# Layer 2's grouped attention: one bank copy moved ahead of four exponentials on ScalarE

## The chip, the cores and the metric

One Trainium2 chip, one of its cores. The metric is the device time of one execution, in microseconds (us); lower is better. The core's engines run beside each other and meet only at semaphores: TensorE (PE: matmuls; PEld: its weight loads), VectorE (DVE), ScalarE (ACT), GpSimd (POOL) and SyncE (SP), which starts transfers.

## The reference, cut to what matters

The kernel computes a decoder of four layers, each with a self-attention, a cross-attention and a mixture of experts, on x of 8 sequences of 128 tokens and 128 features. The change lies in layer 2's self-attention, which has 32 query heads and 16 key and value heads of width 64 (two query heads share a key and a value head), a bias that falls with distance, and a causal mask:

```python
qkv = inputs @ W_qkv                      # inputs: layernorm of x, 128 features
q = ...  # 32 heads of 64
k = ...  # 16 heads of 64, each used by two query heads
v = ...
bias = ALIBI_SLOPES[:, None, None] * rel[None, :, :]
scores = jnp.einsum('bhqd,bhkd->bhqk', q, k) / math.sqrt(HEAD_DIM) + bias[None]
scores = jnp.where(causal[None, None], scores, -jnp.inf)
attn = jax.nn.softmax(scores, axis=-1)
out = jnp.einsum('bhqk,bhkd->bhqd', attn, v)
return out.transpose(0, 2, 1, 3).reshape(B, S, Q_DIM) @ W_out
```

Everything is in float32.

## The kernel before

The program is one launch with an instruction stream per engine, written out by hand; engines wait on counting semaphores, and each engine works through its stream in order. The stages (layer 0's attention to layer 3's experts) follow one another, since each adds to x what the next one reads.

**The stage of the change.** Layer 2's attention runs in two halves (`i` = 0, 1) of four sequences (512 tokens) each. A half has four groups of heads (`GROUPS`), a group eight units (`GU`), so there are 32 units (`UNITS`) in a half and 64 in all. A unit `k` is four heads of one sequence: a tile `a` of 128x512. Units go two by two: the scores of `k` (even) and `k+1` are one block of 16 matmuls (L2460) into banks 0 and 1. "Step k" below is a turn of the loop over `step`; "pair" means an even step and the odd one after it. What happens to unit k:

- its scores: TensorE, L2460, in the even step of its pair
- mask and bias: VectorE, L2534, from the bank into tile `a`; then the row minimum, L2538 (signal `lowest`)
- four exponentials, one for each head: ScalarE, L2509, which wait for `lowest` (signal `exped`)
- one over the sum: VectorE, L2571; the product with it: GpSimd, L2522 (signal `over_sum`)
- the transposes: TensorE, L2442, in step k+3; the copy of the turned probabilities out of their bank: ScalarE, L2502, in step k+3 (signal `probs`)
- the products with the values: TensorE, L2431, in step k+4, which wait for `probs`; their copy out: VectorE, L2561
- the output projection: TensorE, L2417, in step k+5, summed up in bank 7

**The projections in between.** The keys, queries and values of the next group are made while this group's units run: eight parts (`project_part`), one in each of the 24 steps of the first three groups, at the end of TensorE's step. Parts 0 to 5 are one 128x512 matmul (L2382, two instructions in the trace), parts 6 and 7 (values) two of 128x256 (L2386, four instructions). All of them use bank 4, so part n waits until part n-1 has been copied out. Even parts are copied by ScalarE, odd ones by VectorE (`Moved(signal, "AV" * 32)`, `project_part_out`; both show as L341):

```python
elif gg:
    pe.wait_ge(*m.out(n - 1))
```

The order in TensorE's step is: output projection of k-5, values of k-4, transposes of k-3, scores of k and k+1 (even steps only), part `k % 8` of the next group. ScalarE's step before the change is: copy of the probabilities of k-3 (L2502), four exponentials of k (L2509), and in even steps the copy of the part (L341). VectorE's step is: copy of the values' products of k-4, mask and minimum of k, in odd steps the copy of the part, one over the sum of k-1. The last group's eight steps have no part.

Ahead of each half's loop, the eight parts of its first group run from several banks. ScalarE loads the table of its exponential once, at the first L2509 of the first half. SyncE's and GpSimd's transfers have no instruction in this stage's loop.

Of the kernel before, what the change touches and what calls it, by code (L numbers as in the profile page):

```python
# [120 lines left out]
def build_program(nc, d, out):  # L121
    with ExitStack() as ctx:
# [187 lines left out]
        def keep_xnT(eng, who, st, h, bank):  # L310

            eng.wait_ge(*norm[st]["turned"](h + 1))
            copy_out(eng, who, xnT[:, h * BANK:(h + 1) * BANK], banks[bank][:, :]).then_inc(norm[st][f"xn{h}"].sem, 1)
# [25 lines left out]
        def copy_out(eng, who, dst, src):  # L339

            return eng.activation(dst, src, ACT.Copy) if who == "A" else eng.tensor_copy(dst, src)  # L341
# [1979 lines left out]
        GROUPS, GU = NPAIR // KG, 2 * PER  # L2321
# [21 lines left out]
        def projected(i, gg, part):  # L2343

            return 32 * i + 8 * gg + part, banks[FIRST_BANKS[i][part] if gg == 0 else 4]
# [121 lines left out]
        def project_part_out(eng, who, i, gg, part):  # L2467

            g, m = b2g, b2m
            n, bank = projected(i, gg, part)  # L2470
            if m.who[n] != who:
                return
            G0_ = 4 * i + gg
            eng.wait_ge(*m.made(n + 1))
            if part < KG + QG:
                dst, src = (b2["kT"][gg % 2][:, part, :] if part < KG else b2["qT"][gg % 2][:, part - KG, :]), bank[:, :]
                if G0_ >= 2:
                    eng.wait_ge(*g["scored"](GU * (G0_ - 1)))
            else:
                u0 = 2 * (part - KG - QG)  # L2480
                dst, src = b2["v"][gg % 2][:, 4 * u0:4 * u0 + 8, 0:DH], bank[:, :].rearrange("p (a c) -> p a c", c=DH)
                if G0_ >= 2:
                    eng.wait_ge(*g["valued"](GU * (G0_ - 1)))
            copy_out(eng, who, dst, src).then_inc(m.by[who].sem, 1)

        def layer2_attention_act(act):
            g = b2g
            for i in range(2):
                U0 = UNITS * i
                for part in range(8):  # L2490
                    project_part_out(act, "A", i, 0, part)
                if i == 0:
                    keep_xnT(act, "A", "L2_attn", 1, 1)
                for step in range(UNITS + 5):
                    if i == 1:
                        layer2_cross_ahead_act(act, step)
                    k = step - 3
                    if 0 <= k < UNITS:
                        act.wait_ge(*g["probs_turned"](U0 + k + 1))
                        if U0 + k >= 3:  # L2500
                            act.wait_ge(*g["valued"](U0 + k - 2))
                        act.activation(b2["p"][(U0 + k) % 3], banks[2 + k % 2][:, :], ACT.Copy).then_inc(g["probs"].sem, 1)  # L2502
                    k = step
                    if k < UNITS:
                        n = U0 + k
                        act.wait_ge(*g["lowest"](n + 1))
                        for j in range(4):
                            tile = b2["a"][n % 6][:, j * P:(j + 1) * P]
                            o = act.activation(tile, tile, ACT.Exp, bias=b2["mn"][n % 8][:, j:j + 1], scale=-1.0,  # L2509
                                               accum_out=b2["sm"][n % 8][:, j:j + 1])  # L2510
                        o.then_inc(g["exped"].sem, 1)
                        if k // GU + 1 < GROUPS:
                            project_part_out(act, "A", i, k // GU + 1, k % GU)

        def layer2_attention_pool(pool):
            g = b2g
# [112 lines left out]
        def layer2_cross_ahead_act(act, step):  # L2629
            if step == UNITS + 2:  # L2630
                keep_xnT(act, "A", "L2_xattn", 0, 0)
            if step == UNITS + 4:
                act.wait_ge(*weights("L2_xattn"))
                keys_out_act(act, 0)
                keys_out_act(act, 1)
# [755 lines left out]
        @block.scalar  # L3391
        def _(act):
            context = dict(L0_xattn=layer0_context_act)
            for st, work in (("L0_attn", layer0_attention_act), ("L0_xattn", layer0_cross_act),
                             ("L0_ffn", layer0_experts_act), ("L1_attn", layer1_recurrence_act),
                             ("L1_xattn", layer1_cross_act), ("L1_ffn", layer1_experts_act),
                             ("L2_attn", layer2_attention_act), ("L2_xattn", layer2_cross_act),
                             ("L2_ffn", layer2_experts_act), ("L3_attn", layer3_attention_act), ("L3_xattn", layer3_cross_act),
                             ("L3_ffn", layer3_experts_act)):
                if st in context:  # L3400
                    context[st](act)
                if st not in AHEAD:
                    norm_act(act, st)
                if work:
                    work(act)
# [121 lines left out]
```

## Time and profile before

| | us |
|---|---|
| median of 3 runs | 1321.13 (1320.99 to 1324.6) |
| the profiled execution | 1321.3 |
| its span, from the first to the last instruction | 1319.4 |
| around the span | 1.9 |
| TensorE busy with matmuls | 1022.9 (78% of the span) |
| VectorE busy | 774.4 (59%) |
| ScalarE busy | 657.3 (50%) |
| GpSimd busy | 337.7 (26%) |

The engines' shares are means over twelve stages that have different limits. The stage of the change runs from 664 us (its first parts) to about 926 us of the span. In a timeline, a row is a run of like instructions: start, length, engine, line, operation, output and inputs, count, and in brackets how long the engine sat idle before it and what ended that. Starts and lengths are in us. A matmul's end is modelled, so the distances from start to start are the safer figures.

### The profile page before, as it was taken

The numbers are of one execution on the slowest core, as the hardware profiler recorded it, in microseconds if no ns is written. First come the engines' busy times: TensorE is split into PE (matmuls) and PEld (weight loads), VectorE is DVE, ScalarE is ACT, GpSimd is POOL, SyncE is SP. The second block draws the span as 40 slices with busy tenths as digits, with TensorE's granted clock in tenths as the row PEclk, the third lists the DMA queues.
The fourth block names the chain that finished last, engine by engine and source line by source line (L and its number), as shares of the span: only waits on it lengthen the run. The fifth ranks groups of instructions, "written<-read, shape, count | busy, mean of one in ns | idle before, by whom it ended". The sixth has DMA issues, their size and how long they took to land. (4 is left out here: it accounts for less than half of the span.)

```text
span 1319.4 us, 22279 instructions
## 1 busy us (share of the span) xinstructions
PE 1022.9 (78%) x8221; PEld 765.7 (58%) x8221; DVE 774.4 (59%) x1870; ACT 657.3 (50%) x1688; POOL 337.7 (26%) x440
## 2 busy tenths in 40 slices
PE   6267776874997667889988888888679971888998
PEld 4234444453983346679956664566358850456898
DVE  4889995862437358532355555655686766764422
ACT  1168884751656437546446664566113233763443
POOL 2254442842222136200012231224320021111000
PEclk9678988885998768899999999999789995887999
DMA  7200000003562000100000000000212000000000
GB/s 242 80 1 1 1 1 17 1 1 114 152 194 106 0 1 2 57 40 1 1 1 1 1 1 1 1 1 1 108 43 87 1 1 0 1 1 1 1 1 16
DMA packets 31978, 42.46 MB, mean 32 GB/s; under 512 B 7592, under 2 KB 25632, under 8 KB 30592
## 3 DMA queue, kind: packets, MB, share of 16 engines
q1 hardware_dynamic: 30848, 38.95, 9.0%
q0 software_dynamic: 1024, 2.10, 0.5%
q8 instruction: 66, 1.08, 0.4%
q14 instruction: 40, 0.33, 0.1%
HBM read 35.54 MB, written 5.51 MB: 31 GB/s over the span
## 5 line engine op out<-in xcount | busy, mean ns | idle before, releaser
L1287 ACT ACTIVATE arena<-bank,w_L_ffn_b1T 128x512 f32<-128x512 f32 x128 | 86.8, 688 | 100.2 <-PE bank L1229 99.9
L2509 ACT ACTIVATE arena<-arena 128x128 f32<-128x128 f32 x256 | 99.3, 391 | 66.1 <-DVE arena L2538 66.1
L1264 PEld LDWEIGHTS bank<-bufB,arena 128*128 128x128 f32 x1024 | 118.7, 192 | 2.2
L1264 PE MATMUL bank<-bufB,arena 128*128 128x128 f32 x1024 | 119.5, 275 | 0.0
L2522 POOL TENSOR_TENSOR arena<-arena 128x512 f32<-128x512 f32 x64 | 66.7, 1042 | 182.0 <-DVE arena L2571 182.0
L293 POOL TENSOR_TENSOR norm_rstd<-norm_std,minus_half 128x4 f32<-128x4 f32 x24 | 25.5, 1061 | 313.2 <-DVE norm_std L288 313.2
L1324 DVE SCALAR_TENSOR_TENSOR x<-bank,gate_c,x 128x128 f32<-128x128 f32 x128 | 36.0, 344 | 115.7 <-PE bank L1264 115.4
L545 ACT ACTIVATE arena<-arena 128x128 f32<-128x128 f32 x256 | 80.4, 395 | 42.8 <-DVE arena L553 42.8
L1229 PE MATMUL bank<-x_high,w_low 128*128 128x512 f32 x200 | 85.9, 429 | 9.7 <-DVE w_low L1238 7.1
L1229 PE MATMUL bank<-x_high,w_high 128*128 128x512 f32 x200 | 80.9, 404 | 0.0
L1229 PE MATMUL bank<-x_low,w_high 128*128 128x512 f32 x200 | 80.7, 403 | 0.0
L2382 PE MATMUL bank<-xnT,bufA 128*128 128x512 f32 x96 | 52.7, 649 | 22.4 <-ACT arena L341 22.4
L2534 DVE SCALAR_TENSOR_TENSOR arena<-bank,bufA 128x512 f32<-128x512 f32 x64 | 43.9, 685 | 36.2 <-PE bank L2460 36.2
L514 PE MATMUL bank<-arena 128*128 128x512 f32 x64 | 39.6, 712 | 18.9 <-DVE arena L474 18.9
L2834 ACT ACTIVATE arena<-bank 128x512 f32<-128x512 f32 x36 | 21.6, 599 | 61.2 <-PE bank L1229 61.2
L307 PE MATMUL bank<-ident,xc 128*128 128x128 f32 x96 | 21.4, 354 | 39.0 <-DVE xc L299 38.9
L757 POOL TENSOR_TENSOR arena<-arena 128x512 f32<-128x512 f32 x32 | 33.9, 1059 | 64.8 <-DVE arena L876 64.8
L1229 PEld LDWEIGHTS bank<-x_high,w_low 128*128 128x128 f32 x200 | 39.4, 197 | 18.6 <-DVE w_low L1238 7.6
L963 ACT ACTIVATE arena<-bank 128x512 f32<-128x512 f32 x64 | 36.8, 597 | 25.5 <-PE bank L939 25.2
L2502 ACT ACTIVATE arena<-bank 128x512 f32<-128x512 f32 x64 | 37.5, 585 | 23.7 <-PE bank L2442 23.7
L2417 PEld LDWEIGHTS bank<-arena 128*128 128x128 f32 x256 | 36.7, 191 | 21.0 <-issue 13.8
L2431 PE MATMUL bank<-arena 128*64 128x128 f32 x512 | 42.1, 285 | 8.7 <-ACT arena L2502 8.4
(489 smaller groups left out, 2581.5 us busy)
## 6 DMA issues: line engine op xcount, KB each, us to landing
bufB<-in_L_ffn_w SPq DMA_DIRECT2D x28, 256.0 KB, 3.3
bufA<-in_L_ffn_w SPq DMA_DIRECT2D x2, 2048.0 KB, 9.8
bufB<-in_L_ffn_W SPq DMA_DIRECT2D x2, 2048.0 KB, 11.4
bufB<-in_L_ffn_w SPq DMA_DIRECT2D x2, 2048.0 KB, 10.8
bufA<-in_L_ffn_Wgu SPq DMA_DIRECT2D x1, 2304.0 KB, 8.8
bufA<-in_L_attn_Wqkv SPq DMA_DIRECT2D x1, 2048.0 KB, 8.7
rows<-blank SPq DMA_DIRECT2D x2, 960.0 KB, 6.9
results<-arena SPq DMA_DIRECT2D x6, 256.0 KB, 4.1
```

Of the source, the lines that this page charges most:

```text
L514: pe.matmul(banks[k % 2][:, :], qT[:, b * P:(b + 1) * P], m["kM"][k % 4].rearrange("p j t -> p (j t)"), start=True, stop=True).then_inc(s[ ...
L545: m = act.activation(tile[:, j * P:(j + 1) * P], tile[:, j * P:(j + 1) * P], ACT.Exp, bias=low[:, j:j + 1], scale=SCALE)
L963: act.activation(m["p"][n % 4], banks[4 + n % 2][:, :], ACT.Copy).then_inc(s["probs"].sem, 1)
L1229: m = pe.matmul(bank[:, :], a[:, ws], b[:, c], start=n == 0, stop=n == 2)
L1264: i = pe.matmul(bank[:, j * P:(j + 1) * P], h[:, f, j * P:(j + 1) * P], w2[:, u * FF + f * P:u * FF + (f + 1) * P], start=f == 0, stop=f = ...
L1287: act.activation(m["h"][k % 2][:, f, :], banks[f][:, :], ACT.Gelu, bias=b1[:, c:c + 1]).then_inc(g["hidden"].sem, 1)
L2382: o = pe.matmul(bank[:, :], w[:, c * P:(c + 1) * P], xnT[:, i * BANK:(i + 1) * BANK], start=True, stop=True)
L2431: o = pe.matmul(banks[5 + k % 2][64 * t:64 * t + 64, j * P:(j + 1) * P], b2["v"][gg % 2][:, 4 * u + 2 * j + r, :], b2["p"][(U0 + k) % 3][: ...
L2502: act.activation(b2["p"][(U0 + k) % 3], banks[2 + k % 2][:, :], ACT.Copy).then_inc(g["probs"].sem, 1)
L2509: o = act.activation(tile, tile, ACT.Exp, bias=b2["mn"][n % 8][:, j:j + 1], scale=-1.0, accum_out=b2["sm"][n % 8][:, j:j + 1])
L2522: pool.tensor_tensor(tile, tile, bc(b2["rs"][n % 4], 2, P), ALU.mult).then_inc(g["over_sum"].sem, 1)
L2534: dve.scalar_tensor_tensor(tile, banks[r][:, :], -1.0 / np.sqrt(DH).item(), bias[:, h0:h0 + 4, :].rearrange("p h t -> p (h t)"), ALU.mult, ...
```

## The change

In ScalarE's step the copy of the part out of bank 4 moves from behind the four exponentials to ahead of them. It still waits for its part (`m.made`), and the exponentials still wait for `lowest`. Nothing is added or taken away, and no other engine's stream changes.

```diff
                         act.activation(b2["p"][(U0 + k) % 3], banks[2 + k % 2][:, :], ACT.Copy).then_inc(g["probs"].sem, 1)
                     k = step
+                    if k // GU + 1 < GROUPS:
+                        project_part_out(act, "A", i, k // GU + 1, k % GU)
                     if k < UNITS:
                         n = U0 + k
                         act.wait_ge(*g["lowest"](n + 1))
...
                         o.then_inc(g["exped"].sem, 1)
-                        if k // GU + 1 < GROUPS:
-                            project_part_out(act, "A", i, k // GU + 1, k % GU)
```

## Rows read from the trace of the kernel before

**Rows 1.** Page, part 1: busy us (share of the span) xinstructions of each engine.

```profile
PE 1022.9 (78%) x8221; PEld 765.7 (58%) x8221; DVE 774.4 (59%) x1870; ACT 657.3 (50%) x1688; POOL 337.7 (26%) x440
```

**Rows 2.** One line, L341: who waited for it (us, times), the attention's rows.

```profile
  PE bank L2382: 22.4, 18
...
  PE bank L2386: 6.5, 6
```

**Rows 3.** Timeline of TensorE, one pair (units 8 and 9) and the next scores.

```profile
702.24 1.16 PE L2460 MATMUL bank<-arena 64*128 64x128 f32 x16
703.33 1.12 PE L2382 MATMUL bank<-xnT,bufA 128*128 128x512 f32 x2
704.29 0.61 PE L2417 MATMUL bank<-arena 128*128 128x128 f32 x4
704.83 0.66 PE L2431 MATMUL bank<-arena 128*64 128x128 f32 x8
705.42 0.66 PE L2442 MATMUL bank<-ident,arena 128*128 128x128 f32 x4
707.06 1.12 PE L2382 MATMUL bank<-xnT,bufA 128*128 128x512 f32 x2 [0.98 <-ACT arena L341]
708.02 0.61 PE L2417 MATMUL bank<-arena 128*128 128x128 f32 x4
708.56 0.66 PE L2431 MATMUL bank<-arena 128*64 128x128 f32 x8
709.15 0.66 PE L2442 MATMUL bank<-ident,arena 128*128 128x128 f32 x4
709.73 1.16 PE L2460 MATMUL bank<-arena 64*128 64x128 f32 x16
```

**Rows 4.** The same stretch's timeline, VectorE and ScalarE.

```profile
703.43 0.69 DVE L2534 SCALAR_TENSOR_TENSOR arena<-bank,bufA 128x512 f32<-128x512 f32 x1 [1.24 <-PE bank L2460]
704.15 0.69 DVE L2538 TENSOR_REDUCE arena<-arena 128x4 f32<-128x512 f32 x1
...
704.88 0.40 ACT L2509 ACTIVATE arena<-arena 128x128 f32<-128x128 f32 x1 [1.94 <-DVE arena L2538]
...
706.43 0.57 ACT L341 ACTIVATE arena<-bank 128x512 f32<-128x512 f32 x1
...
706.91 0.58 ACT L2502 ACTIVATE arena<-bank 128x512 f32<-128x512 f32 x1
...
708.22 0.69 DVE L341 COPY arena<-bank 128x512 f32<-128x512 f32 x1 [0.94 <-PE bank L2382]
```

**Rows 5.** Timeline of TensorE, a pair of the last group, which has no parts.

```profile
768.21 1.16 PE L2460 MATMUL bank<-arena 64*128 64x128 f32 x16
...
773.04 0.66 PE L2431 MATMUL bank<-arena 128*64 128x128 f32 x8 [1.06 <-ACT arena L2502]
...
774.21 1.16 PE L2460 MATMUL bank<-arena 64*128 64x128 f32 x16
```

**Rows 6.** Timeline, first two pairs of either half: TensorE, and ScalarE's table load.

```profile
672.79 1.28 ACT L2509 ACT_TABLE_LOAD   x1
672.83 1.16 PE L2460 MATMUL bank<-arena 64*128 64x128 f32 x16 [0.69 <-ACT xnT L341]
...
677.64 1.70 PE L2382 MATMUL bank<-xnT,bufA 128*128 128x512 f32 x2 [2.60 <-ACT arena L341]
...
687.24 1.16 PE L2460 MATMUL bank<-arena 64*128 64x128 f32 x16
...
801.53 1.16 PE L2460 MATMUL bank<-arena 64*128 64x128 f32 x16
...
815.07 1.16 PE L2460 MATMUL bank<-arena 64*128 64x128 f32 x16
```

**Rows 7.** Stretches: length, busy PE, PEld, DVE, ACT, POOL; granted clock; DMA share, GB/s.

```profile
679.00:680.00 1.00, 1.00 (x7) 0.73 (x8) 0.62 (x2) 0.13 (x2) 0.00 (x0) 0.50 0.00 0
...
560.00:660.00 100.00, 95.25 (x659) 87.18 (x659) 32.69 (x115) 51.24 (x93) 3.50 (x10) 0.98 0.04 17
```

## The prediction, made before the changed kernel was run

> **What bounds the kernel now.** I read the page first: TensorE is the busiest engine, at 78% of the span, VectorE and ScalarE have far less [rows 1]. That says nothing about this stage, so the next view was the line of the moved copy and who waits for it. L341 stands for all plain bank copies; of its waiters, the two that belong to this loop are L2382 and L2386, TensorE's parts. They sat idle for 22.4 us in 18 waits and 6.5 us in 6, together 28.9 us in 24 waits [rows 2]. There are 24 odd steps with a part in the two halves (12 each), so every odd part waits for ScalarE's copy of the even part before it.
>
> Then I read one pair in the timeline. TensorE puts out the scores at 702.24, the even part at 703.33, goes on to the transposes of 705.42, and then stands still until 707.06: the odd part waits 0.98 us for ScalarE [rows 3]. What ScalarE does meanwhile is in the next rows: the mask starts at 703.43, the minimum at 704.15, the exponentials at 704.88, and only when the four are through, at 706.43, does the copy start; it takes 0.57 us, and TensorE goes on at 707.06, which is 0.63 us after the copy's start [rows 4]. The part had been in its bank since about 704.49, if ScalarE sees a part as soon as VectorE does (VectorE's copy starts at 708.22, 1.16 us after its part's start at 707.06 [rows 3, 4]). So the copy lay ready for 1.94 us behind the exponentials. This closes a ring: scores, mask, minimum, exponentials, copy, odd part, output projection, values, transposes, next scores. One turn is a pair: 709.73 - 702.24 = 7.49 us [rows 3]. TensorE is stopped in each turn, so what this ring gains is gained by the whole kernel: the stages behind it start from its result, and no transfer is waited for in the loop.
>
> **The change part by part.** It moves 24 copies (two halves, 12 even steps); it adds no instruction, no transfer, and no wait that was not there. All times below are from the scores' start (0).
>
> *A settled pair.* The copy starts at 1.09 (even part) + 1.16 = 2.25 instead of 4.19 (706.43). TensorE may start the odd part at 2.25 + 0.63 = 2.88. It isn't there yet: the transposes start at 3.18 and take 0.59 to the next instruction (708.56 to 709.15 to 709.73 shows that distance twice), so it gets to the odd part at 3.77 and no longer waits. TensorE's own work in a pair, from start to start, is 1.09 + 0.96 + 0.54 + 0.59 + 0.59 for the even step and 0.96 + 0.54 + 0.59 + 0.58 for the odd one, in sum 6.44 us [rows 3]. The wait that goes is 7.49 - 6.44 = 1.05 us.
>
> *What stands behind the copy now.* The exponentials of the same unit. Without the copy they start at 704.88 - 702.24 = 2.64. With it they start when ScalarE is free: 2.25 + 0.48 (706.43 to 706.91, copy to the next) = 2.73, so they are 0.09 us late; if nothing of the copy overlapped its follower it would be 2.25 + 0.60, some 0.2 us late. They end at 2.73 + 1.55 (704.88 to 706.43) = 4.28, then comes the copy of the probabilities, 0.39 us earlier than before (706.91 is 4.67), because the part's copy no longer stands between. TensorE can have the values at 4.28 + 0.63 = 4.91; it gets to them at 3.77 + 0.96 + 0.54 = 5.27. The cover is 0.36 us: TensorE itself is the next bound.
>
> *A second reading of that cover.* In the last group, where there is no part, the ring through the probabilities is what stops TensorE (1.06 us at L2431), and one pair takes 774.21 - 768.21 = 6.00 us [rows 5]. That ring with 0.09 to 0.2 us of delay is 6.1 to 6.2 us, below 6.44. Both readings agree that TensorE's work sets the pair. If the full 0.57 us of the copy came on top of the ring, a pair would take 6.57 us, and the gain would be 0.92.
>
> *VectorE and GpSimd.* VectorE copies the odd part at 3.77 + 1.16 = 4.93 until 5.62, and the next even part, at 6.44 + 1.09 = 7.53, needs it: 1.9 us to spare. Scores, transposes and values keep their own waits, which lie earlier than TensorE in this pair. I cost all of them at nothing.
>
> *The first two pairs of a half.* They are not settled. In half 0 they take 687.24 - 672.83 = 14.41 us, in half 1 815.07 - 801.53 = 13.54 [rows 6]. In half 1 the new order is: copy 2.25, exponentials of unit 0 until 4.28 and of unit 1 until 5.83; odd part 2.88, next scores 3.84 and next even part 4.93, seen by ScalarE at 6.09; its copy, then the exponentials of unit 2 from 6.57 to 8.12, the probabilities, the values at 8.75, transposes, next scores at 8.75 + 0.59 + 0.59 = 9.93. That is 3.6 us less. In half 0 the table load of 1.28 us, which ran at 672.79 ahead of the wait [rows 6], stands directly ahead of the first exponential in the stream, so the copy now comes before it: it no longer hides, exponentials of unit 0 from 2.85 + 1.28 = 4.13 to 5.68, and the one-over-the-sum of VectorE and the next mask behind it move too, but the longer way is ScalarE's own: unit 1 until 7.23, copy until 7.71, unit 2 until 9.26, values at 9.89, scores at 11.07: 3.3 us less; 4.5 if the load still hides. Against both: TensorE's clock stood at 0.50, the lower of its two levels (1.2 of 2.4 GHz), at 679 after the idle time that ended at 677.64 [rows 6, 7]. If it falls again, the part and the scores cost about twice; 1.6 us more in each half (the first part's instruction there is 1.70 us long against 1.12 [rows 3, 6], and the scores behind it about 1 us longer). So half 0 gains 1.7 to 4.5, half 1 2.0 to 3.6. I take 3.0 and 2.9, since less idle time makes the fall less likely but does not rule it out.
>
> The Trainium skill (ScalarE: Activation LUTs, What ACT_TABLE_LOAD costs) says that a load also needs a drain, about 1.38 us on top of about 1.28; the row has the 1.28, and the drain can't be told there from the wait for the minimum. By that rule half 0 would gain 1.4 us less, an estimate, and the time would be 1295.8.
>
> *The sum.* 24 pairs have a part; four of them are the starting ones. 20 x 1.05 = 21.0, plus 3.0 and 2.9: 26.9 us. From below: 20 x 0.92 + 1.7 + 2.0 = 22.1. From above: 21.0 + 4.5 + 3.6 = 29.1. It fits the 28.9 us of idle time that can be had at all. The profiled execution is 1321.3 us (span 1319.4 and 1.9 around it), 0.2 above the median of the runs, so the time is 1321.3 - 26.9 = 1294.4, with 1292 to 1299 as the likeliest case's own range.
>
> **The rivals.**
>
> *The exponentials are later than I think, and the wait for the probabilities takes the place of the one removed.* For: in the last group this very wait appears as soon as the parts are gone [rows 5], and the cover is only 0.36 us. Against: the sum above. From there each further 0.1 us in a pair costs 2.0 us. With the ring of 6.00 us delayed by 0.6 to 1.0 us a pair takes 6.6 to 7.0, the gain is 0.9 to 0.5 us in each of 20 pairs, so 18 to 10, and 4 to 2 at the starts: 1299 to 1309.
>
> *Nothing that can be measured.* The idle time moves to another engine's signal that was ready only just before, or a later stage gives it back. Against it: the odd part starts 0.06 us after the copy's end (706.43 + 0.57), so nothing else lies close by accident in all 24 waits; VectorE's copy has 1.9 us to spare. It would be 1318 to 1325.
>
> *Slower: the copy holds up the exponentials.* The copy waits for TensorE's even part, and everything behind it on ScalarE waits along. If a part comes late, the ring of 6.00 us grows by that delay; it passes the old 7.49 when the exponentials are 1.5 us late, so when the part is seen at 3.7 instead of 2.25. The place would be VectorE's copy of the odd part before it, which that part waits for; it would have to slip by 1.9 + 1.4 = 3.3 us. A pair at 8.0 us would give 1321.3 + 24 x 0.5 = 1333. The Trainium skill (TensorE: Matmul & The Clock Gate, Architectural detail) calls ScalarE's queue strictly first in, first out, which is the rule behind this rival; the exponentials, L341 and L2502 stand one behind the other in the rows, as it says.
>
> *More than the sum.* Without any fall of the clock in the first pairs and with the table load still hidden, the time is 1288 to 1292. A denser TensorE could instead be throttled: in layer 1's experts it was busy 95% of 100 us at a granted 0.98 [rows 7], which speaks against that.
>
> **How the numbers follow.** TensorE sets the pair, 1292 to 1299: 0.72. The probabilities' wait, 1299 to 1309: 0.14. More than the sum: 0.06. Nothing: 0.04. Slower: 0.04. About 0.3%, 4 us, is what a measurement of this kernel can tell from no change. So faster 0.92, same 0.04, slower 0.04. The predicted time is 1294.4; the range takes in the upper part of the larger gain and the nearer part of the first rival: 1290 to 1303.
>
> **What would show it.** In the new timeline a settled pair should have 6.4 to 6.5 us from scores to scores, no idle time of L2382 and L2386 in odd steps, ScalarE's L341 at 1.16 us after the even part's start and waiting for it some 1.5 us, and the exponentials 2.7 us after the scores. The pairs of the last group should stay at 6.0 us. The table load should stand behind the first moved copy. I am wrong if L2431 waits for L2502 in pairs that have parts (the first rival), if L2382 still waits in odd steps (the second), or if pairs are longer than 7.5 us (the third).

## The result and the profile after

The changed kernel takes 1292.97 us (median of 8 runs, 1288.16 to 1295.36), the kernel before 1322.32 beside it (8 runs). The medians are 29.4 us apart. The ratio of the means is 0.9769, with a 95% interval from 0.9747 to 0.9791, which is between 27.6 and 33.5 us less. The forecast was 1294.4, a gain of 26.9 us.

The profiled execution of the changed kernel took longer than any of the eight, 1298.12 us (span 1296.2), 23.2 us less than the one before. Inside the stage the difference is larger: from the first part to the last output projection it went from 664.66 to 925.29 us before, 260.63 us, and now goes from 670.81 to 899.46, 228.65 us. The stage gained 32.0 us; the untouched stages around it took 8.8 us more in this execution (6.2 ahead of the stage, 2.6 behind it). That part is told at the end.

One settled pair, TensorE in the timeline of the changed kernel (start, length, engine, line, operation, count, idle time before and what ended it):

```profile
702.55 1.16 PE L2460 MATMUL bank<-arena 64*128 64x128 f32 x16
703.64 1.12 PE L2382 MATMUL bank<-xnT,bufA 128*128 128x512 f32 x2
704.60 0.61 PE L2417 MATMUL bank<-arena 128*128 128x128 f32 x4
705.14 0.66 PE L2431 MATMUL bank<-arena 128*64 128x128 f32 x8
705.73 0.66 PE L2442 MATMUL bank<-ident,arena 128*128 128x128 f32 x4
706.22 1.02 PE L2382 MATMUL bank<-xnT,bufA 128*128 128x512 f32 x2
707.08 0.61 PE L2417 MATMUL bank<-arena 128*128 128x128 f32 x4
707.62 0.66 PE L2431 MATMUL bank<-arena 128*64 128x128 f32 x8
708.21 0.66 PE L2442 MATMUL bank<-ident,arena 128*128 128x128 f32 x4
708.80 1.16 PE L2460 MATMUL bank<-arena 64*128 64x128 f32 x16
```

Against [rows 3] the wait of the second L2382 is gone, and the pair takes 708.80 - 702.55 = 6.25 us instead of 7.49. VectorE and ScalarE in the same stretch (the exponentials are L2511 in this kernel):

```profile
703.74 0.69 DVE L2534 SCALAR_TENSOR_TENSOR arena<-bank,bufA 128x512 f32<-128x512 f32 x1 [1.24 <-PE bank L2460]
704.47 0.69 DVE L2538 TENSOR_REDUCE arena<-arena 128x4 f32<-128x512 f32 x1
...
704.80 0.60 ACT L341 ACTIVATE arena<-bank 128x512 f32<-128x512 f32 x1 [1.30 <-PE bank L2382]
...
705.30 0.39 ACT L2511 ACTIVATE arena<-arena 128x128 f32<-128x128 f32 x1
...
706.84 0.58 ACT L2502 ACTIVATE arena<-bank 128x512 f32<-128x512 f32 x1
```

The order of [rows 4] has turned round: the copy starts 2.25 us after the scores, the exponentials at 2.75 instead of 2.64, and the probabilities' copy at 4.29 instead of 4.67. ScalarE now waits 1.30 us for the part, and TensorE shows no wait. The window view (length; busy PE, PEld, DVE, ACT, POOL; granted clock; DMA share, GB/s) says so for the first two pairs of half 0, its ten settled pairs, and the first two pairs of half 1:

```profile
678.97:690.05 11.08, 8.45 (x57) 4.39 (x57) 7.44 (x14) 8.80 (x35) 3.12 (x3) 1.00 0.00 1
690.05:752.54 62.49, 62.49 (x533) 46.45 (x532) 42.79 (x90) 47.22 (x190) 20.20 (x20) 1.00 0.01 1
791.85:801.90 10.05, 8.29 (x57) 4.38 (x56) 8.81 (x23) 7.50 (x34) 3.12 (x3) 1.00 0.01 2
```

In the ten settled pairs TensorE is busy for all of 62.49 us, 6.25 for each. The same ten pairs in the kernel before, with 9.84 us in which TensorE is not busy, and at the same granted clock of 1.00, so the clock has no share in what they gained:

```profile
687.24:762.22 74.98, 65.14 (x534) 46.72 (x533) 43.74 (x91) 47.47 (x190) 21.28 (x21) 1.00 0.01 1
```

The costliest groups on the page keep only the waits of the first pairs for L2382 (it was 22.4 us in [rows 2]), and L2431 still has its own:

```profile
L2382 PE MATMUL bank<-xnT,bufA 128*128 128x512 f32 x96 | 49.7, 617 | 1.6 <-ACT arena L341 1.6
L2431 PE MATMUL bank<-arena 128*64 128x128 f32 x512 | 42.1, 285 | 10.7 <-ACT arena L2502 10.5
```

The rest for L2382 sits in the first pairs. L2431 waits there too (0.90 and 0.89 us), once in the settled part of half 1 (0.28), and above all, as in [rows 5], in the last group, whose pairs still take 6.00 us (TensorE's timeline):

```profile
758.53 1.16 PE L2460 MATMUL bank<-arena 64*128 64x128 f32 x16
...
763.36 0.66 PE L2431 MATMUL bank<-arena 128*64 128x128 f32 x8 [1.06 <-ACT arena L2502]
...
764.53 1.16 PE L2460 MATMUL bank<-arena 64*128 64x128 f32 x16
```

### The profile page after: what moved, and what is told of

It reads as the page before. It is cut to its first block and busy times, and to the rows that moved or that the text cites. A ratio compares the mean times of both kernels' runs of the same rounds, so it can differ in the third digit from the quotient of the medians.

```text
span 1296.2 us, 22279 instructions
## 1 busy us (share of the span) xinstructions
PE 1019.6 (79%) x8221; PEld 767.0 (59%) x8221; DVE 773.7 (60%) x1870; ACT 657.2 (51%) x1688; POOL 337.0 (26%) x440
## 5 line engine op out<-in xcount | busy, mean ns | idle before, releaser
L2511 ACT ACTIVATE arena<-arena 128x128 f32<-128x128 f32 x256 | 99.2, 390 | 20.0 <-DVE arena L2538 20.0
L2834 ACT ACTIVATE arena<-bank 128x512 f32<-128x512 f32 x36 | 21.6, 599 | 62.8 <-PE bank L1229 61.4
L2382 PE MATMUL bank<-xnT,bufA 128*128 128x512 f32 x96 | 49.7, 617 | 1.6 <-ACT arena L341 1.6
L2431 PE MATMUL bank<-arena 128*64 128x128 f32 x512 | 42.1, 285 | 10.7 <-ACT arena L2502 10.5
L341 ACT ACTIVATE arena<-bank 128x512 f32<-128x512 f32 x36 | 21.5, 596 | 55.8 <-PE bank L2382 37.6
L963 ACT ACTIVATE arena<-bank 128x512 f32<-128x512 f32 x64 | 36.7, 597 | 25.5 <-PE bank L939 25.1
```

Source lines behind the costliest of these rows:

```text
L963: act.activation(m["p"][n % 4], banks[4 + n % 2][:, :], ACT.Copy).then_inc(s["probs"].sem, 1)
L2382: o = pe.matmul(bank[:, :], w[:, c * P:(c + 1) * P], xnT[:, i * BANK:(i + 1) * BANK], start=True, stop=True)
L2431: o = pe.matmul(banks[5 + k % 2][64 * t:64 * t + 64, j * P:(j + 1) * P], b2["v"][gg % 2][:, 4 * u + 2 * j + r, :], b2["p"][(U0 + k) % 3][: ...
```

## The experiments

"Pair" is the distance between two blocks of scores in the settled part of half 0; "stage" is from the first part to the last output projection. The changed kernel has 6.25 and 228.65 us. The edits are shown against the changed kernel. Ratios are to the kernel before, timed beside each run on the same chip: 1324.45 us for the first four runs, 1321.43 for the last three.

**How early is early enough: the copy behind the first exponential.**

```diff
-                    if k // GU + 1 < GROUPS:
-                        project_part_out(act, "A", i, k // GU + 1, k % GU)
...
                         for j in range(4):
+                            if j == 1 and k // GU + 1 < GROUPS:
+                                project_part_out(act, "A", i, k // GU + 1, k % GU)
```

> The copy of the part stands behind the first of the unit's four exponentials instead of ahead of all. Theory (TensorE sets a settled pair at 6.25 us, with 0.15 us of cover over the wait for the probabilities): the copy starts at 2.64 + 0.39 = 3.03 us after the scores, the odd part could start at 3.66, just as TensorE gets to it, so it does not wait; but the copy now stands whole between the exponentials, which end at 4.67 instead of 4.28, so the values can start at 5.30 and TensorE is there at 5.07: a wait of 0.23 us at L2431, a pair of 6.48 us. With 20 settled pairs (4.6 us) and about 1 us in each half's first pairs: some 6.5 us slower than the changed kernel, 1299. Rival (any place that frees the bank before TensorE asks for it is as good): 6.25 us, 1292.5.

1296.57 us, ratio 0.9793 (0.9769 to 0.9818). Pair 6.48 us, stage 234.51, 5.9 us longer than the changed kernel's. The time alone can't separate the two kernels (the intervals overlap), the trace can. One pair of TensorE, with ScalarE's two copies:

```profile
711.58 1.16 PE L2460 MATMUL bank<-arena 64*128 64x128 f32 x16
...
714.62 0.58 ACT L341 ACTIVATE arena<-bank 128x512 f32<-128x512 f32 x1
...
715.25 1.12 PE L2382 MATMUL bank<-xnT,bufA 128*128 128x512 f32 x2
...
716.21 0.61 PE L2417 MATMUL bank<-arena 128*128 128x128 f32 x4
...
716.25 0.57 ACT L2502 ACTIVATE arena<-bank 128x512 f32<-128x512 f32 x1
...
716.88 0.66 PE L2431 MATMUL bank<-arena 128*64 128x128 f32 x8
...
718.05 1.16 PE L2460 MATMUL bank<-arena 64*128 64x128 f32 x16
```

The odd part starts 3.67 us after the scores, as early as in the changed kernel, but the output projection follows it after 0.96 us and not 0.86 (715.25 to 716.21). The values start 5.30 after them, 0.63 us behind the start of the probabilities' copy, where the changed kernel has them at 5.07. So a copy that frees the bank in time is not as good: it stands in the ring through the probabilities. The cover was 0.15 us, and 0.23 us are lost in a settled pair, as expected to the hundredth; by these rows, 0.10 of that would be lost to the later output projection alone. The stage as a whole lost less than the 6.5 us that were expected: the first two pairs of half 0 take 11.20 us, 0.12 more than in the changed kernel and not 1 us more.

**The copy behind the second exponential** (as above with `j == 2`).

> The copy stands behind the second exponential. Theory: it starts at 2.64 + 0.77 = 3.41 us after the scores, the odd part at 4.04, where TensorE is there at 3.67. If a part that has waited costs only its wait, the pair is 6.25 + 0.37 = 6.62 us; if waiting also costs the weight load that otherwise runs ahead (0.96 instead of 0.86 us from the part to the output projection), it is 4.04 + 0.96 + 0.54 + 0.59 + 0.58 = 6.71. L2431 does not wait, L2382 waits about 0.3 us in odd steps. About 8 to 12 us slower than the changed kernel: 1300 to 1304. Rival (the gain comes from the exponentials being split or from TensorE's clock, not from the ring): no steady step with the place of the copy.

1302.99 us, ratio 0.9846 (0.982 to 0.9873), pair 6.73 us, stage 241.73, 13.1 us longer. TensorE in one pair:

```profile
712.51 1.16 PE L2460 MATMUL bank<-arena 64*128 64x128 f32 x16
...
716.57 1.12 PE L2382 MATMUL bank<-xnT,bufA 128*128 128x512 f32 x2 [0.21 <-ACT arena L341]
717.53 0.61 PE L2417 MATMUL bank<-arena 128*128 128x128 f32 x4
...
719.24 1.16 PE L2460 MATMUL bank<-arena 64*128 64x128 f32 x16
```

The odd part waits again, it is 0.96 us from it to the output projection (717.53) and not the changed kernel's 0.86, and the pair is 6.73, by the dearer of the two readings (6.71). The four places of the copy give 6.25, 6.48, 6.73 and, at the end, 7.49 us. The odd part's recorded wait is 0.21 us where about 0.3 was expected. The stage is 1 us above the range that was expected: the first two pairs of half 1 took 13.03 us, where the granted clock averaged 0.90 and 0.85, and the changed kernel has 10.05 at 1.00.

**What a wait at the head of the queue costs: the copy ahead of the probabilities too.**

```diff
+                    if step // GU + 1 < GROUPS:
+                        project_part_out(act, "A", i, step // GU + 1, step % GU)
                     k = step - 3
                     if 0 <= k < UNITS:
                         act.wait_ge(*g["probs_turned"](U0 + k + 1))
...
                     k = step
-                    if k // GU + 1 < GROUPS:
-                        project_part_out(act, "A", i, k // GU + 1, k % GU)
```

> The copy of the part stands ahead of the copy of the probabilities of unit k-3 as well. This is the head-of-line price by itself: in even steps L2502 can't start until the part is in its bank. Theory: the copy at 2.25 us after the scores, the probabilities at 2.73, the values in the odd step at 3.36 where TensorE is there at 2.59: a wait of 0.77 us at L2431 in odd steps, a pair of 7.02 us; 20 pairs x 0.77 = 15 us slower than the changed kernel, 1308. Still faster than the kernel before. Rival (ScalarE has room, so being early never costs): 1292.5.

1303.94 us, ratio 0.9865 (0.9838 to 0.9893), pair 7.05 us, stage 243.88, 15.2 us longer. Timeline of one such place (the probabilities' copy is L2504 here):

```profile
711.62 0.60 ACT L341 ACTIVATE arena<-bank 128x512 f32<-128x512 f32 x1 [1.78 <-PE bank L2382]
712.11 0.59 ACT L2504 ACTIVATE arena<-bank 128x512 f32<-128x512 f32 x1
...
712.75 0.66 PE L2431 MATMUL bank<-arena 128*64 128x128 f32 x8 [0.73 <-ACT arena L2504]
```

The probabilities lay ready behind a copy that waited 1.78 us for its part, and TensorE waits 0.73 us for them in this pair, where 0.77 was expected; the settled pairs are 0.80 us longer than the changed kernel's. The stage lost what was expected (15 us), the time as a whole less: 1308 had been forecast. This is the mechanism of the slower rival, at a smaller price: the place decides, not that the copy is early. The Trainium skill's strict order of ScalarE's queue (TensorE: Matmul & The Clock Gate, Architectural detail) is what the row shows: a finished input did not get past a waiting instruction.

**Is it TensorE alone: VectorE copies every part of the loop.**

```diff
-        b2m = Moved(signal, "AV" * 32)
+        b2m = Moved(signal, ("AV" * 4 + "V" * 24) * 2)
```

> VectorE copies all eight parts of the loop, ScalarE none. Theory (TensorE alone sets a settled pair): 6.25 us as in the changed kernel, since VectorE copies the even part from 2.62 to 3.31 us and TensorE asks for it at 3.67; the time within 0.3% of the changed kernel, 1292. Rival (ScalarE or its copy still sets part of the pair): the pair is shorter than 6.25. Rival (VectorE, with two copies, two masks and two minima in a pair, becomes the bound): longer than 6.25, with L2382 waiting for VectorE's L341 or the exponentials later.

1292.51 us, ratio 0.9774 (0.9755 to 0.9793), pair 6.25 us, stage 228.11. TensorE and VectorE in one pair:

```profile
711.41 1.16 PE L2460 MATMUL bank<-arena 64*128 64x128 f32 x16
...
713.93 0.68 DVE L341 COPY arena<-bank 128x512 f32<-128x512 f32 x1
...
715.08 1.02 PE L2382 MATMUL bank<-xnT,bufA 128*128 128x512 f32 x2
...
717.65 1.16 PE L2460 MATMUL bank<-arena 64*128 64x128 f32 x16
```

Another engine, another order, and the same 6.24 to 6.25 us; TensorE is busy for all of the 62.50 us of the ten settled pairs (686.41 to 748.91). Which engine makes the copy no longer matters to a settled pair.

**The same idea where a wait is left: the last group.** The changed kernel, with the probabilities' copy of every second unit moved between the exponentials of the last group (`probabilities_out` holds the wait and the copy of L2502):

```diff
+            def early(k):
+                return k % 2 == 0 and (GROUPS - 1) * GU <= k + 2 < UNITS
...
                     k = step - 3
-                    if 0 <= k < UNITS:
...
+                    if 0 <= k < UNITS and not early(k):
+                        probabilities_out(U0 + k, k)
...
                         for j in range(4):
+                            if j == 1 and early(k - 2):
+                                probabilities_out(n - 2, k - 2)
```

> The changed kernel, with the same idea applied where its ring still stops TensorE: in the last group's even steps ScalarE copies the probabilities of unit k-2 behind the first of unit k's four exponentials, instead of at the start of the next step. The wait of L2431 there is 1.05 us in four pairs of each half, 8.4 us in all. Theory (the ring through the exponentials sets these pairs): the copy starts at about 3.03 us after the scores, the values at 3.66, about where TensorE is there; the pair falls from 6.00 to 5.0 to 5.2 us (TensorE's own work is 4.95; the probabilities of k-3 may add 0.1 to 0.2), 6 to 8 us faster than the changed kernel: 1285 to 1287. Settled pairs with parts stay at 6.25. Rival (the transposes or the exponentials end these pairs whatever the copy's place): 6.00, 1292.5.

1283.93 us, ratio 0.9716 (0.969 to 0.9742); the changed kernel beside it on the same chip 1288.56, ratio 0.9752 (0.9725 to 0.9779). The time lies 1 us below the 1285 to 1287 that were expected, and the intervals of the two kernels overlap; the stage shows the gain, with 222.12 us, 6.5 less. TensorE in one pair of the last group (the copy is L2496 here):

```profile
755.66 1.16 PE L2460 MATMUL bank<-arena 64*128 64x128 f32 x16
...
757.63 0.66 PE L2431 MATMUL bank<-arena 128*64 128x128 f32 x8 [0.17 <-ACT arena L2496]
...
759.57 0.66 PE L2431 MATMUL bank<-arena 128*64 128x128 f32 x8
...
760.74 1.16 PE L2460 MATMUL bank<-arena 64*128 64x128 f32 x16
```

The pair is 5.08 us instead of 6.00; of the wait of 1.06 us, 0.17 is left, and it has gone to the other L2431, that of the odd step's unit k-3.

**The table load out of the way.** The kernel of the last experiment, with one exponential of zeros into a scratch column at the head of ScalarE's stage:

```diff
+            act.wait_ge(*constants(1))
+            act.activation(warm[:, :], blank[:, 0:1], ACT.Exp).then_inc(*act_step.next())
             for i in range(2):
```

> The same, and one exponential of a 128x1 column of zeros into a scratch tile that nothing reads, at the head of ScalarE's stage, so that the table load is done while ScalarE waits for the first parts. Theory (the load, now behind the first moved copy, delays the first exponentials of half 0): the first two pairs of half 0 take 10.0 us as in half 1 instead of 11.1, about 1 us faster than without; in the time it can't be told from no change. Rival (the load costs nothing there): 11.1.

1280.07 us, ratio 0.9702 (0.9676 to 0.9729), the lowest median of all; stage 221.09 us, 1.03 less than in the last experiment. The first two pairs of half 0 take 10.05 us instead of 11.08, so the exposed load cost 1.03. In the time alone this step can't be told from no change. ScalarE's timeline in this kernel:

```profile
661.54 1.28 ACT L2500 ACT_TABLE_LOAD   x1
662.84 0.20 ACT L2500 ACTIVATE warm<-blank 128x1 f32<-128x1 f32 x1
```

**The changed kernel once more**, for this comparison on one chip.

> The changed kernel as it is, beside the other two on one chip, so that they can be compared directly: 1292.5, settled pairs at 6.25 us, last group's at 6.00.

1288.56 us, 4 us below the 1292.5 that were expected, with the kernel before lower on this chip too. In the trace it repeats itself: pairs of 6.25 and 6.00 us, and again a stage of 228.65.

## Why the prediction came out, point by point

- *The ring through the copy stops TensorE, and it ends when the copy moves.* Right. L2382 does not wait in settled pairs, the copy starts 2.25 us after the scores (forecast 2.25), and behind the second exponential L2382 waits again (6.73 us). Behind the first one it is the ring through the probabilities that sets the pair (6.48).
- *TensorE itself is the next bound.* Right in half 0: it is busy for 62.49 of 62.49 us, and the pair does not change when VectorE makes the copies. In half 1 it is busy for 62.83 of 63.99 us. One pair there, at 808.15, takes 7.75 us (9.05 before): VectorE centres rows for the next stage ahead of its copy of the values' products, after 2.12 us of waiting for GpSimd, and TensorE waits 0.88 us for that copy and 0.28 for L2502. So the sign that was set for the first rival, a wait of L2431 for L2502 in pairs with parts, did show, in this pair and in the first pairs of each half; it did not in the other 19 settled pairs.
- *The settled pair at 6.44 us, a gain of 1.05.* The term that was mis-sized: it measured 6.25 and 1.24. The sum took 0.59 us from the transposes to the odd part, but the rows that it names have scores behind the transposes; with a part behind them it is 0.49 (705.73 to 706.22). And it took 0.96 from the odd part to the output projection, from a part that had waited or that follows the scores; without a wait it is 0.86. In TensorE's weight loads, first before and then after, the odd part's load starts with its matmul at 707.06 where it has waited, and runs ahead of its matmul of 706.22 where not:

```profile
707.06 0.30 PEld L2382 LDWEIGHTS bank<-xnT,bufA 128*128 128x128 f32 x2 [1.22 <-ACT arena L341]
```

```profile
706.12 0.30 PEld L2382 LDWEIGHTS bank<-xnT,bufA 128*128 128x128 f32 x2
```

  Twenty pairs by 0.19 are 3.8 of the 5.1 us by which the stage gained more than the 26.9 that were forecast; the first pairs are another 0.9. The 28.9 us of recorded idle time, which the prediction took for all that can be had, were no ceiling: the stage gained 32.0.
- *The cover of 0.36 us.* Too large by the same 0.2: TensorE reaches the values at 5.07 us and not at 5.27, and the probabilities can be had at 4.92. The cover is 0.15; it held, and the experiment with the first exponential shows the wait for the probabilities as soon as they come 0.38 us later (716.25 is 4.67 us after the scores): 0.23 us a pair.
- *The first two pairs, 11.07 and 9.93 us if the clock holds.* Measured 11.08 and 10.05, at a granted clock of 1.00. The 0.12 us in half 1 are a distance again: the sum took 0.96 from the odd part to the next scores, and it is 1.06 (794.75 to 795.81). Before, the clock averaged 0.88 and 0.87 in these pairs; the fall of [rows 7] did not come back, so the discounted 3.0 and 2.9 us were 3.3 and 3.5. How much of that the clock gave is not separated. ScalarE's timeline of the changed kernel shows the table load behind the first moved copy, as forecast:

```profile
681.22 0.60 ACT L341 ACTIVATE arena<-bank 128x512 f32<-128x512 f32 x1 [2.31 <-PE bank L2382]
...
681.84 1.28 ACT L2511 ACT_TABLE_LOAD   x1
...
683.13 0.40 ACT L2511 ACTIVATE arena<-arena 128x128 f32<-128x128 f32 x1
```

  The Trainium skill's further 1.38 us of drain (ScalarE: Activation LUTs, What ACT_TABLE_LOAD costs) does not show: the load starts 0.02 us after the end of the copy (681.22 + 0.60), and the exponential 1.29 us after the load's start; with the load out of the way, 662.84 follows 661.54 by 1.30. The measurement decides: the exposed load cost 1.03 us.
- *No loss elsewhere.* Right in the stage: the last group's pairs stay at 6.00 us. The predicted time lies 1.4 us from the median, nearer than the sum deserves: its gain of 26.9 us is below the interval of the measured one, 27.6 to 33.5, and the kernel before, at 1322.32, stood 1.0 us above the 1321.3 that the gain was taken from. The two errors partly cancel, which is luck.

## What to carry to other kernels

An engine that works in order holds a bank as long as whatever stands ahead of its copy: put the copy where the producer's next step needs it, behind nothing that takes long, and behind what is ready sooner. That place can be found by writing down for each place which ring is then the longest; here one place too late costs 0.23 us a pair, one place too early 0.80. When a wait goes from an engine that then is the bound, its own work must be summed from rows that did not wait and that have the same neighbours: here a wait also kept TensorE from loading ahead, and the distance behind the transposes depends on what follows them.

## What the runs showed of the hardware

- A matmul that waits for its bank loses more than the wait: its weight load starts late too, and the next group follows later. Here the load starts with its matmul and not 0.1 us ahead of it (707.06 before, 706.12 for 706.22 after), and from the matmul to the next group it is 0.96 us instead of 0.86, in each pair.
- A table load stands directly ahead of the first instruction that needs it, behind all that is ahead of that in the program: at 672.79 in the wait for the minimum before, at 681.84 behind the moved copy after. A plain copy moved ahead of the first exponential thus uncovered a load that had hidden in a wait, for 1.03 us.
- The stages ahead of the change are the same instructions in the first two kernels here and in the one with the copy ahead of the probabilities, but the first part of layer 2's attention starts at 664.66, 670.81 and 661.92 us. The window from 100 to 200 us of the three, in that order (columns as above), has a granted clock of 0.91, 0.88 and 0.94, and TensorE busy the longer the lower it is:

```profile
100.00:200.00 100.00, 75.53 (x664) 47.14 (x664) 91.75 (x195) 85.93 (x252) 45.97 (x49) 0.91 0.00 1
```

```profile
100.00:200.00 100.00, 78.06 (x663) 48.86 (x662) 89.51 (x190) 84.64 (x247) 45.37 (x49) 0.88 0.01 1
```

```profile
100.00:200.00 100.00, 73.85 (x683) 45.77 (x682) 93.44 (x197) 87.65 (x258) 47.32 (x50) 0.94 0.00 1
```

  In the same stretch of time the granted clock thus differs from execution to execution, and the stage's start moves by up to 9 us. That the clock alone moves it is not shown: over the first 660 us its mean is 0.86, 0.86 and 0.88 in that order, and the first two starts are 6.2 us apart. Either way a single profiled execution can't price a change of 5 us in its total. The length of one stage did better here: the changed kernel run once more has 228.65 us again, from 669.27 on. What decides where the clock falls was not tried.
